# Attention's output written as f16 halves and turned by DMA into the projection, in a graph-attention and mixture-of-experts kernel

## Chip, cores and metric

The kernel runs on one core of a Trainium2 chip. The metric is device time in microseconds. Engines are named as the profile names them: PE (matrix multiplications; PEld its weight loads), DVE, ACT, POOL (GpSimd) and SP, which here only issues DMAs.

## The reference

One layer over N = 3327 nodes with D = 256 features: attention masked by a sparse adjacency matrix, 8 heads of 64, and a mixture of 8 experts, two for each node. All arrays are f32.

```python
def gnn(x, adj, Wks, Wqs, Wvs, Wo):
    keys = einsum('nj,hjk->hnk', x, Wks)
    queries = einsum('nj,hjk->hnk', x, Wqs)
    values = einsum('nj,hjk->hnk', x, Wvs)
    atts = einsum('hqk,hmk->hqm', queries, keys) / 8
    atts = softmax(atts - 1e16 * (1 - adj))
    return einsum('hqm,hmk,hko->qo', atts, values, Wo)

def ffn(x, ...):
    gate = softmax(relu(x @ gw1 + gb1) @ gw2 + gb2)
    top_w, top_idx = top_k(gate, 2)
    combine = scatter(softmax(top_w), top_idx)
    return sum(combine[:, e] * (gelu(x @ we1[e] + be1[e]) @ we2[e] + be2[e]) for e in range(8))

x = x + gnn(layernorm(x), adj, ...)
return x + ffn(layernorm(x), ...)
```

## The kernel before

Nodes are padded to 3328, 26 tiles of 128 rows or 13 chunks of 256. Where a product needs f32 accuracy, a value is split into an f16 *high half* (the rounded value) and an f16 *low half* (what is left), and a product is made of three matmuls: high by high, low by high, high by low. Every engine has its own program, and semaphores tie them together; nothing is scheduled by a tool, so the order of each engine is the order in which its code is written. The kernel has three parts.

`project` normalises x (class `Normalise`: moments of all rows, then for each chunk `centre` on DVE, `high` on ACT, `low` on DVE, and `turn`, a DMA transpose issued by SP at L160) and makes queries, keys and values on PE. SP stores each chunk's queries and keys (`store_chunk`, L254 and L256, four pairs of stores in two rounds) from the tile `qk`, which ACT fills at L331. SP, DVE, ACT and PE run over the chunks in hardware loops of two chunks (`Fori`), with the last three written out.

`attend` has 104 steps, one for each chunk of queries and head, in pairs of heads. Keys go through a step in eight groups (4, 3, 3, 3, 3, 3, 3, 4 tiles). For each group PE makes scores (L719 to L721, mask included), ACT takes the exponential twice, in f32 (L648) and as an f16 high half (L650), the low half is their difference, and PE weighs the values with both halves (L735, L737). DVE makes the low halves (L562), but for groups 1 and 3, which POOL makes (L516). Beside this DVE finds the row maximum of the step after the next in 14 blocks (L549 on PE's L698), reduces and negates it (L554, L556), and PE turns it into a row (L706) that ACT copies to `Q2` (L640) ahead of the next step's exponentials. At a step's end ACT copies PE's sum to `out_sb` (L655), DVE inverts its denominators (L567), and POOL adds the two parts (L527) and multiplies by the inverse (L530) into `att`, f32. SP stores `att` to `att_dram` once for two heads (L501), and loads queries, keys' low halves and the masks of the next chunk. SP and POOL run this as hardware loops (`over_pairs`); PE, DVE and ACT have it written out.

`mix` first multiplies attention's output by Wo. SP loads a tile of `att_dram` (L974), ACT makes its high half (L1264), DVE its low half (L1084), PE transposes both (8 transposes of 128 x 128, L1333), ACT copies the turned tile out of PSUM (L1268), PE does 12 matmuls (L1341), and DVE adds x (L1089) and takes moments (L1091). Meanwhile POOL loads the experts' weights, 512 KB at a time, and splits them into halves: high halves by a multiplication with ones (L1028, L1029), a wait, and low halves by a subtraction (L1031, L1032). Then follow the second norm with the gate's two small products, in chunks, with two buffers of normalised rows (`rows`; SP transposes them at L160 and stores them at L985); top-2 and a counting sort of the nodes by expert, mostly on DVE; the experts over sorted blocks of nodes; and the sum of each node's two results.

## Time and profile before

| | us |
|---|---|
| median of 3 runs | 2380.11 (2379.12 to 2381.13) |
| the profiled execution, its own time | 2379.3 |
| its span, first to last instruction | 2377.6 |
| busy: PE, DVE, ACT, POOL | 2109.2, 1920.0, 1769.1, 725.4 |
| mean granted clock of PE | 0.951 of full |
| project, norm and Q, K, V | 0 to 155 |
| attention | 155 to 1926 |
| projection by Wo | 1926 to 2029 |
| second norm and gate | 2029 to 2082 |
| top-2 and sort | 2082 to 2145 |
| experts, sum of results | 2145 to 2377 |

The profile is of one execution. The busy times are sums over the whole span, while the stages have different limits, so the rows below are read stage by stage. Times in the rows are us from the span's start; an operation's duration includes the time in which it has started and is held up.

### The profile page before, as it was taken

What the parts mean: (1) busy time and instruction counts of PE and PEld (TensorE: products, weight loads), DVE (VectorE), ACT (ScalarE), POOL (GpSimd) and SP (SyncE); (2) the same over time, 40 slices, a digit from 0 to 9 for tenths busy, and PEclk for the clock granted to TensorE, in tenths of its full rate; (3) what the DMA queues carried; (4) which work ended last, traced back from release to release, by engine and by line L of the source; (5) the groups of instructions that cost most, each with busy time, mean ns of one, the idle gap of its engine ahead of it and who ended that gap; (6) DMA issues with size and microseconds to landing.
All of it is one profiled execution on the core that took longest, in us unless ns stands there. A gap on an engine that the chain in (4) does not pass through costs nothing. (4 is left out here: it accounts for less than half of the span.)

```text
span 2377.6 us, 63082 instructions
## 1 busy us (share of the span) xinstructions
PE 2109.2 (89%) x23837; PEld 1718.9 (72%) x23838; DVE 1920.0 (81%) x4444; ACT 1769.1 (74%) x2572; POOL 725.4 (31%) x614
## 2 busy tenths in 40 slices
PE   3959999999999999999999999999999956517993
PEld 2636888888888888888888888888878844416882
DVE  4638999999999999999999999999999938573444
ACT  2447989898998989898998989898998843403441
POOL 3002223232322223232222323222232339105771
PEclk9978999999999999999999999999999979558997
DMA  5772233323333333332333233332332145405666
GB/s 138 177 211 64 77 97 82 99 80 86 97 84 91 83 90 85 96 91 75 99 82 98 79 87 97 84 91 79 95 83 53 29 165 182 121 0 112 152 147 212
DMA packets 190092, 240.82 MB, mean 101 GB/s; under 512 B 78752, under 2 KB 146080, under 8 KB 189600
## 3 DMA queue, kind: packets, MB, share of 16 engines
q1 hardware_dynamic: 177488, 207.87, 32.8%
q0 software_dynamic: 8832, 26.22, 3.7%
q8 instruction: 169, 2.77, 0.5%
q10 hardware_dynamic: 3536, 3.41, 0.4%
q14 instruction: 67, 0.55, 0.1%
HBM read 141.09 MB, written 29.49 MB: 72 GB/s over the span
## 5 line engine op out<-in xcount | busy, mean ns | idle before, releaser
L648 ACT ACTIVATE prob<-scores 128x768 f32<-128x768 f32 (+1 forms) x832 | 726.4, 873 | 41.3 <-PE scores L721 26.1
L719 PE MATMUL scores<-Q,K 128*128 128x256 f16 x2704 | 737.9, 273 | 0.2 <-ACT prob_hl L650 0.2
L720 PE MATMUL scores<-Q,K 128*128 128x256 f16 x2704 | 737.6, 273 | 0.0
L650 ACT ACTIVATE prob_hl<-scores 128x768 f16<-128x768 f32 (+1 forms) x832 | 730.0, 877 | 0.0
L562 DVE TENSOR_TENSOR prob_hl<-prob,prob_hl 128x768 f16<-128x768 f32 (+1 forms) x624 | 651.9, 1045 | 59.9 <-ACT prob_hl L650 59.9
L735 PE MATMUL outp<-V,prob_hl 128*128 128x129 f16 x5408 | 586.8, 222 | 3.8 <-DVE prob_hl L562 2.1
L737 PE MATMUL outp<-V,prob_hl 128*128 128x65 f16 x5408 | 563.9, 194 | 0.0
L549 DVE CUSTOM_DVE_ANT_0 ring<-ring,mask 128x512 f32<-128x512 f32 (+1 forms) x784 | 499.0, 672 | 64.2 <-PE ring L698 58.0
L735 PEld LDWEIGHTS outp<-V,prob_hl 128*128 128x128 f16 x5408 | 487.9, 97 | 39.2 <-POOL prob_hl L516 9.5
L698 PE MATMUL ring<-K,Q 128*128 128x512 f16 (+1 forms) x1456 | 476.9, 370 | 39.2 <-ACTq L665 24.5
L737 PEld LDWEIGHTS outp<-V,prob_hl 128*128 128x128 f16 x5408 | 483.2, 98 | 7.1
L549 DVE CUSTOM_DVE_ANT_0 ring<-ring,spare 128x512 f32<-128x512 f32 (+1 forms) x672 | 427.7, 673 | 37.0 <-PE ring L698 32.0
L527 POOL TENSOR_TENSOR out_sb<-out_sb 128x128 f32<-128x128 f32 x104 | 106.1, 1020 | 1031.3 <-ACT out_sb L655 1031.3
L516 POOL TENSOR_TENSOR prob_hl<-prob,prob_hl 128x768 f16<-128x768 f32 x208 | 345.4, 1661 | 239.0 <-ACT prob_hl L650 236.6
L721 PE MATMUL scores<-mask,identb 128*128 128x256 bf16 x1456 | 397.5, 273 | 0.0
L721 PE MATMUL scores<-spare,identb 128*128 128x256 bf16 x1248 | 340.4, 273 | 0.0
L720 PEld LDWEIGHTS scores<-Q,K 128*128 128x128 f16 x2704 | 264.5, 98 | 95.7
L719 PEld LDWEIGHTS scores<-Q,K 128*128 128x128 f16 x2704 | 264.6, 98 | 46.8 <-ACT prob_hl L650 0.7
L698 PEld LDWEIGHTS ring<-K,Q 128*128 128x128 f16 x1456 | 126.7, 97 | 141.5 <-DVE blockmax L549 104.5
L549 DVE DVE_READ_ACCUMULATOR2_ANT blockmax<- 128x1 f32 x1456 | 207.6, 143 | 0.0
L721 PEld LDWEIGHTS scores<-mask,identb 128*128 128x128 bf16 x1456 | 142.3, 98 | 16.8
L721 PEld LDWEIGHTS scores<-spare,identb 128*128 128x128 bf16 x1248 | 121.9, 98 | 14.4
(181 smaller groups left out, 1960.0 us busy)
## 6 DMA issues: line engine op xcount, KB each, us to landing
K<-K SPq DMA_DIRECT2D x104, 416.0 KB, 4.0
stage<-in_adj SPq DMA_DIRECT2D x97, 416.0 KB, 3.3
stage<-in_adj_t SPq DMA_DIRECT2D x97, 416.0 KB, 4.3
stage<-in_we POOLq DMA_DIRECT2D x16, 512.0 KB, 5.1
q_dram<-qk SPq DMA_DIRECT2D x52, 128.0 KB, 2.4
K<-qk SPq DMA_DIRECT2D x52, 128.0 KB, 2.5
Q<-q_dram SPq DMA_DIRECT2D x104, 64.0 KB, 3.3
att_dram<-att SPq DMA_DIRECT2D x52, 128.0 KB, 2.2
```

Of the source, the lines that this page charges most:

```text
L516: g.tensor_tensor(prob_hl[:, i, LO, 0:cols], prob[:, i, 0:cols], prob_hl[:, i, HI, 0:cols], ALU.subtract).then_inc(pool_lo_done, 1)
L527: g.tensor_tensor(o[:, :, 0:DK], o[:, :, 0:DK], o[:, :, DK + 1:VW], ALU.add).then_inc(att_sum, 1)
L549: v.tensor_tensor_reduce(r, r, masks[parity][:, 0, bass.ds(tile * N + kb * MAXCOLS, cols)], 1.0, -3e38, ALU.add, ALU.max, blockmax[:, tile ...
L562: v.tensor_tensor(prob_hl[:, g % 2, LO, 0:cols], prob[:, g % 2, 0:cols], prob_hl[:, g % 2, HI, 0:cols], ALU.subtract).then_inc(lo_done, 1)
L648: a.activation(prob[:, g % 2, 0:cols], scores[:, g % 2, 0:cols], ACT.Exp)
L650: a.activation(prob_hl[:, g % 2, HI, 0:cols], scores[:, g % 2, 0:cols], ACT.Exp).then_inc(probs_done, 1)
L698: pe.matmul(ring[:, b % 2, 0:cols], Q[:, parity, h, tile * P:(tile + 1) * P], K[:, h, kb * MAXCOLS:kb * MAXCOLS + cols], start=True, stop= ...
L719: pe.matmul(o, K[:, h, t * P:(t + 1) * P], Q[:, parity, h, :], start=True, stop=False)
L720: pe.matmul(o, K2[:, u, t * P:(t + 1) * P], Q2[:, u, :], start=False, stop=False)
L721: last = pe.matmul(o, identb[:, :], masks[parity][:, 1, t * C:(t + 1) * C], start=False, stop=True)
L735: pe.matmul(outp[:, u, tile, 0:VW], prob_hl[:, g % 2, HI, at], V[:, t, h, :], start=(t == 0 and tile == 0), stop=False, skip_group_check=True)
L737: last = pe.matmul(outp[:, u, tile, 0:DK + 1], prob_hl[:, g % 2, LO, at], V[:, t, h, 0:DK + 1], start=False, stop=(t == TILES - 1), skip_g ...
```

## The change

Attention's output leaves `attend` as two f16 halves. POOL's work on it (`scale_out`) now comes one step later, behind the two low halves of the next step, and has four operations; `att_dram` has rows of 2 KB, all high halves and then all low halves of a node. In `mix`, 13 DMA transposes of 256 x 1024 bring it from DRAM straight into the layout that the matmuls want, six of them in flight; PE's transposes, ACT's copies and DVE's low halves there are gone. The experts' weights come from the host as one array in 105 pieces; POOL splits one piece of 158 columns in each step of attention (`halve_weights`), SP loads the pieces and stores the halves to `w_dram`, and four DMAs on ACT's queue load all of them behind the gate. The small loads of `mix` and x (now in three pieces) are issued from ACT. The second norm has four `rows` buffers in place of two, and a buffer's transpose and store share one semaphore. SP and POOL in `attend`, all engines in `project` and the gate are written out without hardware loops.

```diff
+X_LOADS = ((0, 3), (3, 8), (8, CHUNKS))
+TURNED = 6
+EXPERT = KT * HID + MT * D
+W_PIECE = -(-E * EXPERT // (CHUNKS * H))
+ROWS = 4
...
 def by_twos(eng, body):
-    with eng.Fori(0, CHUNKS // 2) as two:
+    for two in range(CHUNKS // 2):
...
     def high(self, a, c, i):
+        r = c % self.buffers
         a.wait_ge(self.s["xn"], c * 2 + 2)
-        a.wait_ge(self.turned_in[i], (c - i) * 8 + 16)
-        if self.rows_stored:
-            a.wait_ge(self.rows_stored[i], (c - i) * 8 + 16)
-        a.activation(self.xh[:, i], self.xn[:, i], ACT.Copy).then_inc(self.s["xh"], 1)
+        a.wait_ge(self.turned_in[r], self.landings * (c // self.buffers + 1))
+        a.activation(self.xh[:, r], self.xn[:, i], ACT.Copy).then_inc(self.s["xh"], 1)
...
-            with sp.Fori(0, TURNS) as two:
+            for two in range(TURNS):
...
+def over_ahead(eng, prepare, use, ahead=2):
+    for c in range(ahead):
         for part in prepare:
-            part(c, i)
...
+            part(c, c % 2)
+    for c in range(CHUNKS):
+        n = c + ahead
+        use(c, c % 2, [lambda part=part: part(n, n % 2) for part in prepare] if n < CHUNKS else [])
...
-        att = sb("att", [P, 2, 2 * DK], F32)
+        att = sb("att", [P, 2, 2, 2 * DK], F16)
...
+            def load_weights(s):
+                sp.dma_start(w32[:, :], w_all[s]).then_inc(w_in, 16)
...
+                    sp.wait_ge(w_halves, s * 2 + 2)
+                    sp.dma_start(w_dram[:, :, bass.ds(s * W_PIECE, W_PIECE)], w16[:, :, :]).then_inc(w_stored, 16)
+                    load_weights(s + 1)
+                    if u == 0 and step:
+                        store_att(*divmod(step // 2 - 1, PAIRS))
...
-            def pair_of_steps(step, c, pair, parity, nxt, last):
-                for u in range(2):
-                    s = step + u
-                    for group in POOL_GROUPS:
-                        low_half(s, group)
-                    o = out_sb[:, u]
...
-                    g.tensor_tensor(o[:, :, 0:DK], o[:, :, 0:DK], o[:, :, DK + 1:VW], ALU.add).then_inc(att_sum, 1)
...
-                    g.tensor_tensor(att[:, :, u * DK:(u + 1) * DK], o[:, :, 0:DK],
-                                    inv[:, u, :].unsqueeze(2).to_broadcast([P, 2, DK]), ALU.mult).then_inc(att_done, 1)
+            def scale_out(s):
...
+                g.wait_ge(out_copied, s + 3)
+                g.tensor_tensor(o[:, :, 0:DK], o[:, :, 0:DK], o[:, :, DK + 1:VW], ALU.add).then_inc(out_chain, 1)
+                g.wait_ge(out_chain, s * 3 + 1)
+                g.wait_ge(inv_done, s + 1)
+                g.wait_ge(stored, (s - u) * 16 + 32)
+                over_dims = inv[:, u, :].unsqueeze(2).to_broadcast([P, 2, DK])
+                g.tensor_tensor(att[:, HI, :, u * DK:(u + 1) * DK], o[:, :, 0:DK], over_dims, ALU.mult).then_inc(out_chain, 1)
+                g.tensor_tensor(o[:, :, DK + 1:VW], o[:, :, 0:DK], over_dims, ALU.mult).then_inc(out_chain, 1)
+                g.wait_ge(out_chain, s * 3 + 3)
+                g.tensor_tensor(att[:, LO, :, u * DK:(u + 1) * DK], o[:, :, DK + 1:VW],
+                                att[:, HI, :, u * DK:(u + 1) * DK], ALU.subtract).then_inc(att_done, 1)
+
+            def halve_weights(s):
+                g.wait_ge(w_in, 16 * (s + 1))
+                if s:
+                    g.wait_ge(w_stored, 16 * s)
+                g.tensor_copy(w16[:, HI, :], w32[:, :]).then_inc(w_halves, 1)
+                g.wait_ge(w_halves, s * 2 + 1)
+                g.tensor_tensor(w16[:, LO, :], w32[:, :], w16[:, HI, :], ALU.subtract).then_inc(w_halves, 1)
...
+            for s in range(CHUNKS * H):
+                for group in POOL_GROUPS:
+                    low_half(s, group)
+                if s:
+                    scale_out(s - 1)
+                halve_weights(s)
+            scale_out(CHUNKS * H - 1)
...
+            for c in range(CHUNKS):
+                if c >= TURNED:
+                    sp.wait_ge(proj_done, 2 * (c - TURNED) + 2)
+                sp.dma_start_transpose(attT_in[:, c % TURNED], att_dram[c].rearrange("t p a d -> (t p) (a d)")).then_inc(att_in[c % TURNED], 16)
...
+            for (first, end), loaded in zip(X_LOADS, x_in):
+                v.wait_ge(loaded, 16)
+                for t in range(2 * first, 2 * end):
+                    v.wait_ge(proj_done, t + 1)
+                    v.tensor_tensor(x1[:, t, :], proj[:, t % 2, 0:D], x1[:, t, :], ALU.add).then_inc(x1_done, 1)
...
+            for w, first in ((w1, 0), (w2, E * KT * HID)):
+                for part in (HI, LO):
+                    a.dma_start(w[:, part].rearrange("p e k n -> p (e k n)"),
+                                w_dram[:, part, first:first + E * KT * HID]).then_inc(w_loaded, 16)
...
+            for t in range(TILES):
+                c, u = divmod(t, 2)
+                pe.wait_ge(att_in[c % TURNED], 16 * (c // TURNED + 1))
+                if t >= 2:
+                    pe.wait_ge(x1_done, t - 1)
                 for n, (ap, wp, k) in enumerate((ap, wp, k) for k in range(AT) for ap, wp in TERMS):
...
+                    last = pe.matmul(proj[:, u, 0:D], attT_in[:, c % TURNED, ap * AT + k, u * P:(u + 1) * P], wo[:, wp, k, :],
...
-            pe.wait_ge(w_split, E)
+            pe.wait_ge(w_loaded, 64)
```

On POOL, in one step of attention, before:

```order
L516 TENSOR_TENSOR prob_hl<-prob,prob_hl 128x768 [waits probs_done]
L515 REGISTER_ALU
L516 TENSOR_TENSOR prob_hl<-prob,prob_hl 128x768 [waits probs_done]
L525 REGISTER_ALU
L527 TENSOR_TENSOR out_sb<-out_sb 128x2x64 [waits stored,out_copied]
L528 REGISTER_ALU
L530 TENSOR_TENSOR att<-out_sb,inv 128x2x64 [waits inv_done,att_sum]
```

and now (`w` are the weight pieces `w32` and `w16`):

```order
L527 TENSOR_TENSOR prob_hl<-prob,prob_hl 128x768 [waits probs_done] x2
L534 TENSOR_TENSOR out_sb<-out_sb 128x2x64 [waits out_copied]
L539 TENSOR_TENSOR att<-out_sb,inv 128x2x64 [waits stored,inv_done,out_chain]
L540 TENSOR_TENSOR out_sb<-out_sb,inv 128x2x64
L542 TENSOR_TENSOR att<-out_sb,att 128x2x64 [waits out_chain]
L549 CAST w<-w 128x158 [waits w_stored,w_in]
L551 TENSOR_TENSOR w<-w 128x158 [waits w_halves]
```

Before, the add and the multiplication stood behind a step's low halves and waited for that step's end, ahead of the next step's low halves; now they are the previous step's, and six operations follow each second low half.

On PE, a tile at the start of the projection, before:

```order
L1333 MATMUL hid_ps<-identm,hid_hl 128x128 [waits att_lo]
L1333 MATMUL hid_ps<-identm,hid_hl 128x128 x7
L1338 REGISTER_ALU
L1341 MATMUL proj<-smallw,attT 128x256 [waits att_t]
L1341 MATMUL proj<-smallw,attT 128x256 x11
L1329 REGISTER_ALU
```

and now (`xT` holds the turned attention output, `att_in1` is a buffer's DMA transpose):

```order
L1296 MATMUL proj<-smallw,xT 128x256 [waits att_in0,small_lo]
L1296 MATMUL proj<-smallw,xT 128x256 x11
L1296 MATMUL proj<-smallw,xT 128x256 [waits att_in0]
L1296 MATMUL proj<-smallw,xT 128x256 x11
L1296 MATMUL proj<-smallw,xT 128x256 [waits x1_done,att_in1]
```

The eight transposes of a tile, which waited for DVE's low half, are gone, and the 12 matmuls wait for a DMA.

On SP, one chunk of the project stage, before:

```order
L160 ISA [waits norm_xl]
L160 DMA_TRANSPOSE xT<-rows 128x8x128
L252 ISA
L254 ISA [waits qk_free]
L254 DMA q_dram<-qk 64x2x512
L256 ISA
L256 DMA K<-qk 64x4x256
```

and now:

```order
L168 DMA_TRANSPOSE xT<-rows 128x8x128 [waits norm_xl]
L260 DMA q_dram<-qk 64x2x512 [waits qk_free]
L262 DMA K<-qk 64x4x256
L260 DMA q_dram<-qk 64x2x512
L262 DMA K<-qk 64x4x256
```

The instructions between the DMAs, which compute addresses and waits of the loop, are gone.

## Rows read from the trace of the kernel before

**Rows 1.** Busy time by stage: length, engines' busy us, PEclk, DMA share, GB/s

```profile
155.00:1926.00 1771.00, 1726.45 (x20592) 1408.17 (x20592) 1589.26 (x3902) 1561.38 (x2179) 490.23 (x418) 0.99 0.31 85
...
1935.00:2029.00 94.00, 58.39 (x520) 46.39 (x520) 67.94 (x78) 30.39 (x51) 75.80 (x50) 0.85 0.58 199
...
2041.00:2082.00 41.00, 24.57 (x234) 19.33 (x234) 20.05 (x57) 22.58 (x64) 0.00 (x0) 0.50 0.63 154
2082.00:2145.00 63.00, 10.38 (x82) 8.23 (x80) 48.64 (x65) 1.73 (x4) 0.10 (x1) 0.55 0.00 0
```

**Rows 2.** Timeline of ACT, one step of attention: start, us, engine, line, operation

```profile
1016.80 0.87 ACT L650 ACTIVATE prob_hl<-scores 128x768 f16<-128x768 f32 x1
```

**Rows 3.** Timeline of DVE, the same step

```profile
1017.77 0.95 DVE L562 TENSOR_TENSOR prob_hl<-prob,prob_hl 128x768 f16<-128x768 f32 x1
...
1019.36 0.17 DVE L556 TENSOR_SCALAR neg<-rowmax 128x2 f16<-128x2 f32 x1
```

**Rows 4.** Timeline of POOL, the same step, and the end of attention

```profile
1015.46 1.65 POOL L516 TENSOR_TENSOR prob_hl<-prob,prob_hl 128x768 f16<-128x768 f32 x1 [1.93 <-ACT prob_hl L650]
...
1922.93 0.41 POOL L527 TENSOR_TENSOR out_sb<-out_sb 128x128 f32<-128x128 f32 x1 [8.53 <-ACT out_sb L655]
1923.41 0.40 POOL L530 TENSOR_TENSOR att<-out_sb,inv 128x128 f32<-128x128 f32 x1
```

**Rows 5.** Timeline of DVE, projection

```profile
1948.14 0.69 DVE L1084 TENSOR_TENSOR hid_hl<-hid,hid_hl 128x512 f16<-128x512 f32 x1 [12.50 <-ACT hid_hl L1264]
...
1961.25 4.68 DVE L1084 TENSOR_TENSOR hid_hl<-hid,hid_hl 128x512 f16<-128x512 f32 x1
...
1966.81 1.66 DVE L1084 TENSOR_TENSOR hid_hl<-hid,hid_hl 128x512 f16<-128x512 f32 x1
```

**Rows 6.** Timeline of POOL, projection

```profile
1961.07 0.54 POOL L1039 DMA_DIRECT2D stage<-in_we  x1
1961.63 1.91 POOL L1028 TENSOR_TENSOR w<-stage,one 128x1024 f32 x1
1963.48 1.89 POOL L1029 TENSOR_TENSOR w<-stage,one 128x1024 f32 x1
```

**Rows 7.** Timeline of SP's queue, project stage: in the loop, and behind it

```profile
88.35 0.62 SPq L254 DMA_DIRECT2D q_dram<-qk  x1
...
89.99 0.61 SPq L254 DMA_DIRECT2D q_dram<-qk  x1
...
132.46 0.68 SPq L254 DMA_DIRECT2D q_dram<-qk  x1
...
133.85 0.62 SPq L254 DMA_DIRECT2D q_dram<-qk  x1
```

**Rows 8.** Timeline of PE, projection at full clock and gate at half

```profile
2003.76 1.47 PE L1341 MATMUL proj<-smallw,attT 128*128 128x256 f16 x12
...
2057.55 1.46 PE L1358 MATMUL proj<-xT,smallw 128*128 x12
```

**Rows 9.** Timeline of SP's queue, gate stage

```profile
2057.19 1.24 SPq L160 DMA_TRANSPOSE xT<-above  x1
...
2060.17 1.24 SPq L160 DMA_TRANSPOSE xT<-above  x1
```

**Rows 10.** Busy time in a window, projection's loads (columns as rows 1)

```profile
1935.00:1950.00 15.00, 5.19 (x38) 4.19 (x39) 2.36 (x6) 2.27 (x5) 3.00 (x7) 0.61 1.07 377
```

**Rows 11.** Timeline of DVE, the end of the projection

```profile
2029.02 1.32 DVE L111 TENSOR_TENSOR work<-stats 128x26 f32<-128x26 f32 x1
2030.27 2.15 DVE L112 TENSOR_TENSOR work<-stats 128x26 f32<-128x26 f32 x1
2032.34 0.19 DVE L113 TENSOR_TENSOR work<-stats 128x26 f32<-128x26 f32 x1
...
2035.06 0.74 DVE L144 TENSOR_SCALAR above<-x,moments,rstd 128x256 f32<-128x256 f32 x2 [0.21 <-DVEq L135]
```

**Rows 12.** Waits of ACT's line L331, project stage: releaser, idle us, times

```profile
  DMA K<-qk: 28.1, 20
```

More of the change, by code:

```diff
@@ L102, in moments_of @@
             v.wait_ge(sem, 16)
-            with v.Fori(first, end) as c:
+            for c in range(first, end):
                 for u in range(2):
@@ L792, in _, with mix @@
             written_out(pair_of_steps)
[L795 removed]
+def mix(nc, x, att_dram, xn_dram, y_dram, table_values, w_o, gw1, gb1, gw2, gb2, w_dram, be1, be2, before, out):
     with ExitStack() as ctx:
@@ L949, in over_tiles @@
         def over_tiles(engine, body):
-            with engine.Fori(0, CHUNKS - 1) as c:
+            for c in range(CHUNKS - 1):
                 for u in range(2):
```

237 lines of the change are left out of this document (74 added, 163 removed).

## The prediction

> **What bounds the kernel now.** I read the busy time by stage first [rows 1]. Attention is 1771 of the 2377.6 us: PE is busy 1726 of them, DVE 1589, ACT 1561, POOL only 490. With 13 chunks of queries by 8 heads it has 104 steps of 17 us, and three engines are nearly full in each, so what is put on POOL is cheap only if it keeps out of their way. The projection stage (1935 to 2029) is the reverse: PE 58 of 94 us, and DVE and POOL at 68 and 76. Second, the timelines of a middle step engine by engine, which show where a step has slack; third, the same of the projection.
>
> A step turns on this chain: the last exponential of group 4 on ACT (L650, ends at 1017.67) [rows 2], DVE's low half of that group (L562, 1017.77 to 1018.72), the last block of the row maximum, the negated maximum (L556, 1019.36 to 1019.53) [rows 3], PE's turn of that row, then ACT's copy and next exponentials. L556 ends 0.81 us behind the end of L562, and PE finds it without a visible pause, so I take **no slack** behind this L562: what delays it is paid in every step.
>
> **Attention, POOL.** Before, POOL does low halves g1 and g3 (1.65 each) [rows 4], and the add and multiply of the step before (L527, L530; 0.41 and 0.40 when alone, 0.48 from start to start) lie ahead of g1. The change moves them behind g3 and makes of them four operations: add, HI = o·inv, o·inv once more, LO = their difference; then come a cast of 158 columns and a subtraction for the weights. Low half g3 ends at 1017.11; L562 of group 4 comes 0.66 later [rows 3, 4]. By then the new chain is at: add 0 to 0.41, HI 0.48 to 0.88, o·inv (no wait between the two) 0.88 to about 1.25. So L562 arrives **inside HI**.
>
> Whether that costs is shown in the projection, where DVE's L1084, a subtraction of two SBUF tensors like L562, meets POOL's weight split. Alone it takes 0.69; beside POOL 1.66 to 4.68 [rows 5]: the two engines shut each other out. At 1961.25 it came while POOL issued a DMA, 0.38 ahead of POOL's first multiply L1028, yet it ended only at 1965.93, 0.56 behind the end of the second, L1029 (1965.37) [rows 6]. So a waiting DVE operation lost **again** to a multiply that follows another with no wait, and got in at the next place, where POOL has a semaphore to wait for. L1028 to L1029, a broadcast multiply behind a broadcast multiply, is the form of HI and o·inv.
>
> Case A goes by that: L562 gets in at 1.25, ends, as L1084 did, some 0.14 short of its own 0.95 later, at 2.06 instead of 1.61: +0.4, of which I take 0.33 on PE's row turn, since the turn has a few hundredths of slack and the chain could start 0.05 sooner. One step in eight mends masks on DVE and comes later than the chain: 91 steps x 0.33 = **+30 us**. If L562 gets in between the two multiplies, it ends near 0.88 + 0.81 = 1.69: +0.08 less the slack, 0 to +4 us, taken as +2 (case B). The low half g1 now starts up to 0.1 sooner; nothing waits for that. LO, cast and subtraction come behind the L562 of group 4 and can meet that of group 5 (1019.43 on); it has other work of DVE around it, and I price it at nothing, with the cover gone at the 0.3 a step that case A costs too.
>
> The Trainium skill, "SBUF — State Buffer", section "SBUF: two separate sides", says that the pair of ports DVE shares with GpSimd is an exclusive lock, held by whichever starts first for that whole instruction. By that rule L562 would wait for HI alone, so it speaks for case B; it says nothing on who is next, and the lost second turn at L1029 is why I don't go by it.
>
> **Attention, SP and memory.** Each step adds an 80 KB load and an 80 KB store, each pair of steps one more store of attention's output. SP waits for the split weights before these; the next step's loads of K2, Q2 and masks queue behind, and are wanted a good part of a step later. DMA share is 0.31 here [rows 1]; two loads and stores more leave it below 0.4. Nothing, 0 to +5. **At its end** two POOL operations more (0.4 each) and a second store's issue (0.62, as SP's L254 [rows 7]) stand ahead of mix: **+1.5**.
>
> **Projection.** Now tiles come at 3 to 5 us because PE's transposes wait for L1084 and that for POOL. All of that is gone. Left are 13 DMA transposes of 512 KB, the loads, 12 matmuls a tile, and two DVE operations of 0.4. PE's 12 matmuls take 1.47 from first start to last end at the full 2.4 GHz [rows 8], so 26 tiles at most 38; at 1.2 GHz as many of half the columns take 1.46, so 26 tiles some 66 to 75. I take the clock as mixed (mean 0.85 of full in this stage [rows 1]), with PE behind the DMA.
> The price of a 512 KB transpose from DRAM isn't in the trace. Those of the gate stage, 256 KB from SBUF, take 1.24 of SP's time to issue [rows 9], so 2.48 for twice the tiles; DMA's share of 0.63 over 41 us [rows 1] for about 25 transfers of 256 KB says 1.03 each, so at least 2.1 for 512 KB. Ends: 2.1 and, if DRAM halves the pace, 5.2; I take 2.6, nearest to the issue row: 13 x 2.6 = 34 us. The loads (x, biases, w_o, tables: 5.1 MB) at the 377 GB/s of [rows 10] take 13.5. 47.5 us of transfers from about 1928.5 end near 1976; 4 for the last chunk and 5 for gaps give 1985 against 2029.02 [rows 11]: -44. The first two of the norm's small operations, L111 and L112, took 1.32 and 2.15 beside POOL where others of their shape take 0.2 (L113) [rows 11]: -3. Together **-47**; ends -18 (5.2 a transpose) and -56 (2.1, no gaps); at the low clock all through some -29.
>
> The Trainium skill, "DMA: Bandwidth & Descriptors", section "Latency and other measured facts", gives a DMA transpose 261 GB/s, an estimate of 2.0 us for 512 KB; the sum would be 8 us lower by it. No run here shows one of that size from DRAM.
>
> **Gate and experts.** Thirteen chunks took 41 us [rows 1], 3.15 each; where PE doesn't wait for a transpose the pace is 2.98 [rows 9]. Four buffers take that wait away, 13 x 0.17 = 2.2, but four chunks are prepared first: **-2** (-5 to +2). What is late next is the chain PE, ACT, DVE within a chunk. The clock was low all through [rows 1], and I leave it so. The 8.4 MB of split weights are loaded during the sort (2082 to 2145), where DMA share is 0.00 [rows 1]; at 377 GB/s they take 22 us of its 63, so nothing; if that cover were gone, 22. Their four issues on ACT, behind the gate and ahead of its exponentials: **+0.5** (0 to +2).
>
> **Project.** SP's pair of stores goes out every 1.64 us in the loop (88.35 to 89.99) and every 1.39 where code is already written out (132.46 to 133.85) [rows 7]. Two pairs a chunk: 0.5 sooner. ACT's copy L331 waits for these stores 20 times, 28.1 us in all [rows 12], so it counts: 11 chunks, **-5** (0 to -10).
>
> **Sum**, on the profiled execution's 2379.3 us, 0.8 below the median of the runs: -5 + 30 + 1.5 - 47 - 2 + 0.5 = -22, so **2357 us**.
>
> **The rivals.** *B, DVE gets in between the two multiplies.* +2 in place of +30: 2329 us. For it: waits are short here, POOL's operations last 0.4 and not 1.9. Against: the lost turn at L1029 [rows 5, 6].
> *C, the lock is kept through the semaphore gaps too.* L562 waits for LO as well (1.65) and ends at 2.46, +0.85 a step; through cast and subtraction (some 2.4) 1.6. At 0.85 x 91 = 77 the time is 2404, at 1.6 it is 2473: **slower**. All else saves 52, so it decides from 0.57 us a step. Against it: L1084 did get in at the gap behind L1029.
> *D, DRAM transposes take 5.2.* The projection gives 18, not 47: with A's attention 2386, slower by a little; with B's 2358. For it: the source is rows of 2 KB in DRAM, which no transpose before read; against it, the gate's transposes are paced by issue rather than data.
>
> **How the numbers follow.** A 0.46, B 0.33, C 0.11, D 0.10 (0.06 with A's attention, 0.04 with B's). The likeliest gives 2357. The range is 2320 to 2380: its low end is B with 9 more from project and projection, its high end A at the low clock (2375) and a little of D; C, most of D at 2386 and thin tails are left out, 2 in 10. A measurement of this kernel tells 0.2%, 4.8 us, from no change. Faster by more: A but for its tail, B and a part of D, 0.81; within: 0.05; slower: C and the rest of D, 0.14.
>
> **What would show it.** In A the attention stage is 28 to 34 us longer, L562 of group 4 lasts about 1.4 where it lasted 0.95, and ends some 0.7 to 0.8 behind POOL's second multiply; in B it ends behind the first; in C behind LO or later. The projection has no L1084 and no weight split, PE waits for DMA, and the first centring (L144, at 2035.06 before [rows 11]) comes 47 us nearer to attention's end. Wrong would be: attention unchanged (slack that I didn't see), PE and not DMA as the bound of the projection, or a wait for weights ahead of the experts.

## The result, and the profile after

The changed kernel takes 2327.39 us (median of 4 runs, 2324.87 to 2330.45), the kernel before 2380.62 in the same runs: a ratio of 0.9774, 95% interval 0.9757 to 0.9792, so faster by 53 us. The forecast was 2357, a gain of 23: the direction and the range (2320 to 2380) held, the size did not. The time is rival B's (2329).

The profiled execution took 2328.55 us, its span 2326.2. I cut both spans at the same six instructions: ACT's table load for the first exponential (L648, now L675; the exponential itself starts 3.9 us behind it before, 4.5 after), the end of the last exponential, mix's first DMA, the first centring of the second norm, the gate's first exponential, POOL's first indirect load.

| stretch | before | after | change | forecast |
|---|---|---|---|---|
| project, to that table load | 188.0 | 182.9 | -5.1 | -5 |
| attention, to the last exponential | 1731.9 | 1733.9 | +1.9 | +30 |
| from there to mix's first DMA | 6.5 | 7.4 | +0.9 | +1.5 |
| projection, to the first centring | 108.6 | 59.0 | -49.6 | -47 |
| gate, to its exponential | 48.3 | 47.6 | -0.7 | -1.5 |
| top-2 and sort, to the first indirect load | 61.5 | 62.9 | +1.3 | 0 |
| experts and sum | 232.7 | 232.5 | -0.2 | 0 |

One term is wrong by 28 us; the others by 2.6 at most, 1.4 on balance. A single trace tells the first stretch to some 2 us only: where that stage is as before, the table load starts at 187.9 to 190.0 in six traces, and where it is as in the change, at 182.9 to 185.2 in eleven. The busy time by stage after the change (window, length, PE, PEld, DVE, ACT and POOL busy us, PEclk, DMA share, GB/s):

```profile
150.00:1922.00 1772.00, 1728.23 (x20592) 1415.80 (x20592) 1617.24 (x3902) 1560.93 (x2179) 710.07 (x834) 0.99 0.35 95
...
1930.00:1985.00 55.00, 39.31 (x312) 32.61 (x312) 26.93 (x69) 3.41 (x4) 0.00 (x0) 0.84 0.88 202
1985.00:2030.00 45.00, 23.36 (x234) 18.74 (x234) 23.50 (x66) 22.33 (x65) 0.00 (x0) 0.50 0.72 164
2030.00:2093.00 63.00, 11.06 (x79) 8.59 (x79) 47.49 (x62) 1.72 (x4) 0.00 (x0) 0.55 0.29 125
```

Against [rows 1], POOL has 220 us more to do in attention, DVE's busy time there is 28 us longer, and the stage is as long as before. The projection has no POOL work, and DMA share is 0.88 where it was 0.58.

The timeline of POOL in a step of attention after the change (L527 is the second low half, L534 the add, L539 HI, L540 o·inv, L542 LO), to be read against [rows 4]:

```profile
1011.59 1.65 POOL L527 TENSOR_TENSOR prob_hl<-prob,prob_hl 128x768 f16<-128x768 f32 x1 [2.03 <-ACT prob_hl L677]
1013.19 0.41 POOL L534 TENSOR_TENSOR out_sb<-out_sb 128x128 f32<-128x128 f32 x1
1013.68 0.40 POOL L539 TENSOR_TENSOR att<-out_sb,inv 128x128 f16<-128x128 f32 x1
1014.04 1.11 POOL L540 TENSOR_TENSOR out_sb<-out_sb,inv 128x128 f32<-128x128 f32 x1
1015.23 0.42 POOL L542 TENSOR_TENSOR att<-out_sb,att 128x128 f16<-128x128 f32 x1
```

and of DVE (L589 is the low half of group 4, L583 the negated maximum), against [rows 3]:

```profile
1013.86 1.03 DVE L589 TENSOR_TENSOR prob_hl<-prob,prob_hl 128x768 f16<-128x768 f32 x1
...
1015.53 0.17 DVE L583 TENSOR_SCALAR neg<-rowmax 128x2 f16<-128x2 f32 x1
1015.61 1.11 DVE L589 TENSOR_TENSOR prob_hl<-prob,prob_hl 128x768 f16<-128x768 f32 x1
```

L589 comes at 1013.86, while HI runs (1013.68 to 1014.08), 0.62 behind the end of POOL's low half. It lasts 1.03, not 0.95, and ends at 1014.89, 0.81 behind HI. **POOL's o·inv is the one that waits**: 1.11 us where L539, the same product with an f16 result, takes 0.40. In the trace L589 is waiting when HI ends in 83 steps; it got in ahead of o·inv in all 83.

In the projection, PE after the change:

```profile
1933.37 5.30 PE L1296 MATMUL proj<-smallw,xT 128*128 128x256 f16 x24 [14.08 <-DVE smallw L1056]
1940.73 2.79 PE L1296 MATMUL proj<-smallw,xT 128*128 128x256 f16 x24 [2.06 <-DMA xT<-att_dram]
1948.04 31.22 PE L1296 MATMUL proj<-smallw,xT 128*128 128x256 f16 x264 [4.51 <-DMA xT<-att_dram]
```

and the first of the norm's small operations (L118) and the first centring (L151) on DVE, against L111 and L144 of [rows 11]:

```profile
1980.21 0.20 DVE L118 TENSOR_TENSOR work<-stats 128x26 f32<-128x26 f32 x1
...
1983.17 0.73 DVE L151 TENSOR_SCALAR above<-x,moments,rstd 128x256 f32<-128x256 f32 x2 [0.23 <-DVEq L142]
```

PE waits 14.08 us for the halves of the small weights, then 2.06 and 4.51 for transposes, and from 1948.04 on for nothing: 264 matmuls in 31.2 us, 1.42 a tile at a mean granted clock of 0.93 of full, and 1.31 a tile from 1955 on, where it is 1.00. DVE then sits idle for 0.42 of each tile, waiting for PE. So the transfers and the small weights bound the stage up to the third chunk, and PE from there.

### The profile page after: what moved, and what is told of

Its sections match the earlier page's. It is cut to its first block and busy times, and to the rows that moved or that the text cites. A ratio compares the mean times of both kernels' runs of the same rounds, so it can differ in the third digit from the quotient of the medians.

```text
span 2326.2 us, 60003 instructions
## 1 busy us (share of the span) xinstructions
PE 2089.8 (90%) x23629; PEld 1712.3 (74%) x23630; DVE 1898.4 (82%) x4418; ACT 1738.0 (75%) x2519; POOL 866.8 (37%) x981
## 5 line engine op out<-in xcount | busy, mean ns | idle before, releaser
L675 ACT ACTIVATE prob<-scores 128x768 f32<-128x768 f32 (+1 forms) x832 | 727.0, 874 | 39.6 <-PE scores L748 23.9
L527 POOL TENSOR_TENSOR prob_hl<-prob,prob_hl 128x768 f16<-128x768 f32 x208 | 344.1, 1654 | 1031.9 <-ACT prob_hl L677 1031.9
L589 DVE TENSOR_TENSOR prob_hl<-prob,prob_hl 128x768 f16<-128x768 f32 (+1 forms) x624 | 673.3, 1079 | 58.3 <-ACT prob_hl L677 56.6
L762 PE MATMUL outp<-V,prob_hl 128*128 128x129 f16 x5408 | 585.4, 221 | 2.9 <-DVE prob_hl L589 2.1
L725 PE MATMUL ring<-K,Q 128*128 128x512 f16 (+1 forms) x1456 | 482.7, 370 | 37.8 <-ACTq L692 24.4
L762 PEld LDWEIGHTS outp<-V,prob_hl 128*128 128x128 f16 x5408 | 490.2, 97 | 25.9 <-DVE prob_hl L589 3.4
L1028 POOL DMA_INDIRECT stage<-xn_dram,source_i x68 | 70.5, 1037 | 189.3 <-DVEq L1180 168.9
```

Of the source, the lines that this page charges most:

```text
L527: g.tensor_tensor(prob_hl[:, i, LO, 0:cols], prob[:, i, 0:cols], prob_hl[:, i, HI, 0:cols], ALU.subtract).then_inc(pool_lo_done, 1)
L589: v.tensor_tensor(prob_hl[:, g % 2, LO, 0:cols], prob[:, g % 2, 0:cols], prob_hl[:, g % 2, HI, 0:cols], ALU.subtract).then_inc(lo_done, 1)
L675: a.activation(prob[:, g % 2, 0:cols], scores[:, g % 2, 0:cols], ACT.Exp)
L725: pe.matmul(ring[:, b % 2, 0:cols], Q[:, parity, h, tile * P:(tile + 1) * P], K[:, h, kb * MAXCOLS:kb * MAXCOLS + cols], start=True, stop= ...
L762: pe.matmul(outp[:, u, tile, 0:VW], prob_hl[:, g % 2, HI, at], V[:, t, h, :], start=(t == 0 and tile == 0), stop=False, skip_group_check=True)
L1028: g.indirect_dma_start(taken[n % TAKEN][:, h, :], None, xn_dram[:, :], bass.IndirectOffsetOnAxis(ap=source_i[:, n * 2 + h:n * 2 + h + 1], ...
```

## Experiments

The theory was now: a step has next to no slack behind the low half of group 4 (as forecast), but a waiting DVE operation gets the ports at the end of whatever POOL operation is on, so HI alone is paid. The rival: it is held as long as the forecast said, but a step has slack that hides it. And a question stood open: why L1084 lost in the projection [rows 5, 6].

**Does a step have slack?** One more multiplication of 256 columns ahead of HI:

```diff
+                g.tensor_tensor(held[:, :, :, :], o[:, :, 0:DK].unsqueeze(1).to_broadcast(for_both),
+                                inv[:, u, :].unsqueeze(1).unsqueeze(3).to_broadcast(for_both), ALU.mult)
                 g.tensor_tensor(att[:, HI, :, u * DK:(u + 1) * DK], o[:, :, 0:DK], over_dims, ALU.mult).then_inc(out_chain, 1)
```

> The changed kernel with one more multiplication on POOL, 128 x 256 into a scratch tile, between the add and HI; its result isn't used. DVE's low half of group 4 then comes 0.66 us behind POOL's second low half while that operation runs (about 0.48 to 1.15) and can start at about 1.15, where in the change it starts at about 0.88. Theory 1 (no slack behind that low half, as the prediction had it): 0.27 to 0.30 us in seven of eight steps, +25 to +28 us, 2352 to 2356 us. Theory 2 (a step has some tenths of slack there, and that is why the forecast of +30 failed): 0 to +8 us, 2325 to 2335 us.

Measured: 2346.52 us (2345.33 to 2347.43), 19 over the change. POOL (L541 is the added operation, L543 HI) and DVE (L593 group 4, L587 the negated maximum) in one step:

```profile
1005.95 0.62 POOL L541 TENSOR_TENSOR held<-out_sb,inv 128x256 f16<-128x256 f32 x1
1006.53 1.12 POOL L543 TENSOR_TENSOR att<-out_sb,inv 128x128 f16<-128x128 f32 x1
```

```profile
1006.09 1.30 DVE L593 TENSOR_TENSOR prob_hl<-prob,prob_hl 128x768 f16<-128x768 f32 x1
...
1008.02 0.17 DVE L587 TENSOR_SCALAR neg<-rowmax 128x2 f16<-128x2 f32 x1
```

L593 gets in behind the added operation (1006.57), and now HI waits. In the median step L593 ends 1.88 behind POOL's low half where the change has 1.66, 0.22 later, and a step takes 16.693 where it took 16.517, 0.18 more. So four fifths of a delay are paid; the 0.03 that the change itself adds (1.66 against 1.63) is not. The slack is some 0.04 us. That is theory 1, though the time lies between the two ranges: the delay came out smaller than the 0.27 to 0.30 expected, and a fifth of it is not paid.

**Does the place on POOL matter?** The four operations ahead of the low halves, where two had been:

```diff
             for s in range(CHUNKS * H):
+                if s:
+                    scale_out(s - 1)
                 for group in POOL_GROUPS:
                     low_half(s, group)
-                if s:
-                    scale_out(s - 1)
                 halve_weights(s)
```

> The changed kernel with one edit: the four operations on attention's output stand ahead of POOL's two low halves again, where the two stood before. Theory 1 (place matters, since a step has no slack): add, HI and o*inv come behind DVE's low half of group 0 (L562 before, 1009.97 to 1011.19) and end, with LO, some 1.7 us later, so the low half of group 1 starts about 0.9 us later than before (1011.89) and ends near 1014.4; ACT's exponential of group 3, which writes over that group's buffer, began at 1013.85, so ACT would wait some 0.5 us in each step: about +50 us against the change, 2375 to 2385 us. Theory 2 (place on POOL is indifferent): attention as in the change, 2323 to 2331 us.

Measured: 2398.25 us (2396.34 to 2399.05), 71 over the change and slower than the kernel before (ratio 1.0069, 1.0053 to 1.0086). A step is 0.80 longer. Who waited for POOL's low halves of a step (us, times), here:

```profile
  PEld outp L762: 103.5, 104
  PE outp L762: 74.4, 103
  ACT prob L675: 57.3, 103
```

and in the change:

```profile
  PEld outp L762: 1.2, 2
  PE outp L762: 0.6, 1
  ACT prob L675: 0.4, 1
```

Theory 1, and 13 us more than its range: PE (L762) waits as well, 0.7 in each of 103 steps, where two steps had waited. Moving the work behind the low halves is what lets four operations cost nothing where two had stood.

**Why did L1084 lose?** Two variants of the kernel before change POOL's split. In the first, high halves are the weights added to themselves; in the second, each multiplication is cut in two.

```diff
-                g.tensor_tensor(w1[:, HI, e], stage1[:, u], one[:, :].unsqueeze(2).to_broadcast([P, KT, HID]), ALU.mult)
+                g.tensor_tensor(w1[:, HI, e], stage1[:, u], stage1[:, u], ALU.add)
```

> The kernel before with L1028 and L1029 as the sum of the staged weights with themselves, so that POOL reads two whole tensors and no single element over and over. High halves are then twice the weights and low halves their negatives, which no duration depends on. Theory F (form: a multiplication by one broadcast element keeps the ports for the operation behind it): DVE's L1084 now gets in behind L1028, and none lasts over about 2.9 us; the 4.1 to 4.7 us cases are gone. Theory W (waiting: a DVE operation that has waited over some 1.2 us misses its turn): L1084 still loses at L1028 to L1029, cases of 4.2 to 5 us stay.

```diff
+                for k in range(KT):
+                    g.tensor_tensor(w1[:, HI, e, k], stage1[:, u, k], one[:, :].to_broadcast([P, HID]), ALU.mult)
```

> The kernel before with L1028 and L1029 each cut into two multiplications of 512 columns, by the same broadcast element. Theory F (form): L1084 loses at each of the four, the cases of 4.1 to 4.8 us stay. Theory W (waiting): the first piece ends 1 us sooner, L1084 has waited under 1.2 us by then and gets in; cases over 3 us are gone. The time as before, 2370 to 2382 us, by either.

Measured: 2383.47 and 2383.19 us. DVE's subtraction in the kernel before, with the added weights and with the halves (shortest, median, longest in ns):

```profile
L1084 DVE TENSOR_TENSOR hid_hl<-hid,hid_hl x26: 673/1633/4685, 1934.4 to 2023.0; 128x512 f16<-128x512 f32 x26
```

```profile
L1084 DVE TENSOR_TENSOR hid_hl<-hid,hid_hl x26: 673/1663/4716, 1937.2 to 2027.8; 128x512 f16<-128x512 f32 x26
```

```profile
L1088 DVE TENSOR_TENSOR hid_hl<-hid,hid_hl x26: 675/1560/4955, 1934.2 to 2023.3; 128x512 f16<-128x512 f32 x26
```

The longest case stays in both. With halves, POOL (L1043 issues a load, L1029 and L1031 are the four pieces) and DVE:

```profile
1961.40 0.54 POOL L1043 DMA_DIRECT2D stage<-in_we  x1
1961.95 2.04 POOL L1029 TENSOR_TENSOR w<-stage,one 128x512 f32 x2
1963.95 2.03 POOL L1031 TENSOR_TENSOR w<-stage,one 128x512 f32 x2
```

```profile
1961.74 4.79 DVE L1088 TENSOR_TENSOR hid_hl<-hid,hid_hl 128x512 f16<-128x512 f32 x1 [0.17 <-ACT hid_hl L1268]
```

It comes at 1961.74 and ends at 1966.53, 0.55 behind the fourth piece (1965.98), so it lost at three ends, the first 1.26 us behind its start; a case that came at 2018.10 lost at an end 0.88 behind its start. With the added weights one case waited only 0.55 us for the end of L1028 and lost too. Form (theory F), length and waiting time (theory W) are out. What the losing cases have in common is a load issued by POOL right ahead: in all of them the first multiplication starts 0.02 us behind the end of an issue. The last split has no issue ahead of it, and with the added weights DVE's subtraction got in between its L1028 and L1029.

**POOL's own loads taken away**, in the kernel before:

```diff
                     g.wait_ge(w_split, two * 2 + u + 1)
-                    g.dma_start(stage1[:, u], we1[two * 2 + u + 2]).then_inc(stage_in[u], 16)
-                    g.dma_start(stage2[:, u], we2[two * 2 + u + 2]).then_inc(stage_in[u], 16)
```

> The kernel before, without the twelve loads that POOL issues between the splits of the experts' weights; the first two experts' weights are split over and over, so the experts' results aren't the reference's. POOL's chain in the projection is then L1028, L1029, wait, L1031, L1032, wait, with no DMA issue in it. Theory D (a DMA issue right ahead of the first operation is what makes a waiting DVE operation lose until POOL's next wait): L1084 now gets in behind L1028 as it does behind L1031, and none lasts over 2.6 us. Theory N (something else in that pair): cases of 3.5 to 4.7 us stay.

Measured: 2370.91 us. The subtraction (now L1082), and one meeting of it with L1028 and L1029:

```profile
L1082 DVE TENSOR_TENSOR hid_hl<-hid,hid_hl x26: 673/1314/1727, 1936.5 to 2006.5; 128x512 f16<-128x512 f32 x26
```

```profile
1961.49 2.11 POOL L1028 TENSOR_TENSOR w<-stage,one 128x1024 f32 x1 [0.19 <-POOL w L1032]
1963.57 2.34 POOL L1029 TENSOR_TENSOR w<-stage,one 128x1024 f32 x1
```

```profile
1962.73 1.42 DVE L1082 TENSOR_TENSOR hid_hl<-hid,hid_hl 128x512 f16<-128x512 f32 x1
```

L1082 comes at 1962.73, L1028 ends at 1963.60, L1082 at 1964.15, and L1029 is the one that waits (2.34). It did so all five times that it waited at that end; with the loads, in the kernel before, it lost five of five. Up to L111 the stage is 19 us shorter (83.7 after mix's first DMA, against 102.6). Up to the first centring it is 10 us shorter, since the norm's small operations now meet POOL's splits (L115 takes 1.99, L117 2.10), and the whole kernel 9. So POOL's loads are part of the cause of the lost turn. Seven more kernels asked what about them: five put loads on POOL into attention of the changed kernel, two edit the split of the kernel before.

First, in the change, SP's load of the weights' next piece made by POOL, right ahead of HI:

> The changed kernel with the load of the next weight piece issued by POOL, between the waits and HI, in place of SP. Theory D (the DMA issue): the low half of group 4 comes while POOL issues (about 0.48 to 1.05 us behind POOL's second low half) and loses to HI and to o*inv, ends near 2.6 where it ends at 1.66 in the change: 0.8 to 0.95 in seven of eight steps, +70 to +90 us, about 2400 to 2418 us. Theory N: it gets in behind the issue or behind HI, ends at 1.9 to 2.3, +12 to +50 us, 2340 to 2378 us.

```diff
+                    g.dma_start(w32[:, :], w_all[s + 1]).then_inc(w_in_pool, 16)
                 g.tensor_tensor(att[:, HI, :, u * DK:(u + 1) * DK], o[:, :, 0:DK], over_dims, ALU.mult).then_inc(out_chain, 1)
```

Measured: 2340.13 us (2339.98 to 2340.28), 13 over the change. POOL (L538 the issue, L539 HI) and DVE:

```profile
1017.60 0.58 POOL L538 DMA_DIRECT2D w<-in_w_all  x1 [0.30 <-POOL out_sb L531]
1018.21 0.55 POOL L539 TENSOR_TENSOR att<-out_sb,inv 128x128 f16<-128x128 f32 x1
```

```profile
1017.55 0.96 DVE L589 TENSOR_TENSOR prob_hl<-prob,prob_hl 128x768 f16<-128x768 f32 x1
```

DVE comes at 1017.55, 0.05 ahead of the issue, goes through it in its plain 0.96, and HI waits for it. So the median step does not test theory D, whose operation comes during the issue. In twelve of the eighth steps, which mend masks, it does, 0.49 to 0.50 behind the issue's start:

```profile
313.74 0.58 POOL L538 DMA_DIRECT2D w<-in_w_all  x1 [0.30 <-POOL out_sb L531]
314.34 0.41 POOL L539 TENSOR_TENSOR att<-out_sb,inv 128x128 f16<-128x128 f32 x1
```

```profile
314.24 1.33 DVE L589 TENSOR_TENSOR prob_hl<-prob,prob_hl 128x768 f16<-128x768 f32 x1
```

There it waits for HI, though HI starts 0.10 behind it, and ends 0.82 to 0.83 behind HI, while o·inv waits for it, in all twelve. Of theory D the first lost turn is there and the second is not, so theory D as I had put it is out. Against the change's trace, attention's steps are 6.7 us longer in all, 2.9 of that in the eighth steps, and the end takes 13.2 to mix's first DMA for 7.4: POOL's DRAIN instruction, behind its last operations, lasts 8.96 where it lasted 0.53.

Two issues of half a piece each, ahead of the add:

> The changed kernel with the next weight piece loaded by POOL in two halves, both issued right behind its second low half and ahead of the add, so that DVE's low half of group 4 (0.62 to 0.76 us behind that) comes during the second issue, as L1084 did in the kernel before. Theory D (an operation of DVE that comes during the second of two issues, or during the operation dispatched behind it, is kept out until POOL's next wait): it can start at the end of the add, about 1.5, and ends near 2.3 where it ends at 1.66 in the change; 0.5 to 0.6 in seven of eight steps, +45 to +55 us, 2370 to 2385 us. Theory E (an issue doesn't keep DVE out at all, as with the single issue): it ends at 1.6 and the time is 2328 to 2345 us, as with the single issue.

```diff
+                    for part in range(2):
+                        half = slice(part * W_PIECE // 2, (part + 1) * W_PIECE // 2)
+                        g.dma_start(w32[:, half], w_all[s + 1][:, half]).then_inc(w_in_pool, 16)
                 g.tensor_tensor(o[:, :, 0:DK], o[:, :, 0:DK], o[:, :, DK + 1:VW], ALU.add).then_inc(out_chain, 1)
```

Measured: 2339.95 us; the low half of group 4 ends at 1.58 in the median step. In 89 steps it comes during the second issue, 0.05 to 0.21 behind its start, and does not wait for the add: theory E, for this place.

Two issues ahead of the add, of loads with rows of 4 KB:

> The changed kernel with two loads of 512 KB (rows of 4 KB, from DRAM to DRAM, nothing uses them) issued by POOL behind its second low half and ahead of the add, as large as those of the kernel before. Theory S (size: an issue of 4 KB rows keeps DVE out until POOL's next wait, one of 0.3 or 0.6 KB rows doesn't): DVE's low half of group 4 ends near 2.3 us behind POOL's second low half, where it ended at 1.58 with the small issues; +0.5 a step, 2375 to 2395 us. Theory L (not the size but the loop of the projection, where the next operation is dispatched by registers while the issue runs): it ends at 1.6, 2335 to 2350 us.

```diff
+                for part in range(2):
+                    g.dma_start(scratch[part], w_by_rows[:, part * 1024:(part + 1) * 1024]).then_inc(copied, 16)
```

The reverse, in the projection of the kernel before: the loads cut to rows of 0.3 KB.

> The kernel before, with each of POOL's twelve later loads cut down to 79 columns (rows of 316 bytes), the splits as they were, so that most weights stay those of the first two experts and the experts' results aren't the reference's. Theory S (size): DVE's L1084 gets in between L1028 and L1029 and none lasts over 2.6 us, as without the loads. Theory L (the loop and its dispatch): cases of 3.5 to 4.7 us stay.

```diff
-                    g.dma_start(stage1[:, u], we1[two * 2 + u + 2]).then_inc(stage_in[u], 16)
+                    g.dma_start(stage1[:, u, 0, 0:79], we1[two * 2 + u + 2][:, 0, 0:79]).then_inc(stage_in[u], 16)
```

Measured: 2341.37 us with the large issues, the low half again at 1.58; 2379.16 us with the small ones in the projection, and there

```profile
L1084 DVE TENSOR_TENSOR hid_hl<-hid,hid_hl x26: 675/1663/4742, 1935.6 to 2021.1; 128x512 f16<-128x512 f32 x26
```

so size alone is not it. Then POOL's hardware loop of the kernel before, written out:

> The kernel before with POOL's loop over the experts' weights written out, loads and splits as they were. Theory L (the hardware loop: the next operation is dispatched with registers while the issue runs): DVE's L1084 gets in between L1028 and L1029 wherever it waits there, none lasts over 2.6 us. Theory P (what follows the two issues: a pair of operations with no wait between them): cases of 3.5 to 4.7 us stay.

```diff
-            with g.Fori(0, E // 2 - 1) as two:
+            for two in range(E // 2 - 1):
```

Measured: 2378.44 us, and the long cases stay:

```profile
L1084 DVE TENSOR_TENSOR hid_hl<-hid,hid_hl x26: 673/1662/4279, 1935.6 to 2024.0; 128x512 f16<-128x512 f32 x26
```

Then, in the change, the whole sequence of the projection: two issues and two multiplications of 256 columns behind each other, ahead of the add (the issues as above):

> The kernel with two small issues in attention, and behind them two broadcast multiplications of 256 columns with no wait between them (their results aren't used), then the add: issue, issue, multiply, multiply, as in the projection of the kernel before, but written out. Theory L: DVE's low half of group 4 comes during the second issue and gets in at once, ends at 1.6 us behind POOL's second low half; what is added on POOL costs little, 2338 to 2350 us. Theory P: it is kept out until POOL's wait behind the add, ends near 3.5, over 1 us more in each step, above 2430 us.

```diff
+                for part in range(2):
+                    g.tensor_tensor(held[:, part], inv[:, u, :].unsqueeze(2).unsqueeze(3).to_broadcast(for_all),
+                                    inv[:, u, :].unsqueeze(2).unsqueeze(3).to_broadcast(for_all), ALU.mult)
```

Measured: 2365.11 us, the low half at 1.58 in the median. In 80 steps it came 0.06 to 0.16 behind the second issue's start and ran at once, so that the multiplications met no waiting operation. In nine it came 0.18 to 0.21 behind that start, waited for the first multiplication (1.79 to 1.83 us in all) and got in ahead of the second. The time, 38 us over the change, lies above theory L's 2338 to 2350; I put that down to the longer chain on POOL and did not follow it. The last edits this kernel: one issue in place of two, so that the multiplications stand where DVE comes:

> As the kernel with two issues and two multiplications, but with one issue (the whole weight piece), so that POOL is at its first multiplication (about 0.55 to 1.17 us behind its second low half) when DVE's low half of group 4 comes, and the next multiplication and the add follow with no wait. Theory Q (an operation of DVE that comes during the first operation behind an issue is kept out until POOL's next wait; one that comes during the issue itself is not): it gets in behind the add, ends near 2.95 where it ends at 1.66 in the change; about 1.1 in seven of eight steps, 2430 to 2480 us. Theory R (in attention it gets in at the first end of a POOL operation whatever is ahead): it ends at 2.0, 2350 to 2380 us.

```diff
-                    for part in range(2):
-                        half = slice(part * W_PIECE // 2, (part + 1) * W_PIECE // 2)
-                        g.dma_start(w32[:, half], w_all[s + 1][:, half]).then_inc(w_in_pool, 16)
+                    g.dma_start(w32[:, :], w_all[s + 1]).then_inc(w_in_pool, 16)
```

Measured: 2394.36 us, between the two ranges. POOL (L535 the issue, L538 the two multiplications, in one row) and DVE:

```profile
1025.27 0.58 POOL L535 DMA_DIRECT2D w<-in_w_all  x1
1025.88 1.97 POOL L538 TENSOR_TENSOR held<-inv 128x256 f16<-128x256 f32 x2
```

```profile
1025.94 1.44 DVE L595 TENSOR_TENSOR prob_hl<-prob,prob_hl 128x768 f16<-128x768 f32 x1
```

L595 comes 0.06 behind the first multiplication's start (1025.88 to 1026.50), ends at 1027.38, 0.88 behind its end, and the second is held up (1.97 for two that take 0.62 each). So theory R on the turn: it got in at the first end, 89 times of 89. The step is 0.67 longer for a low half that ends 0.39 later, more than the group 4 delay explains; what else the longer chain costs I didn't follow.

**The other terms.** SP's loop in the project stage, put back:

```diff
-            for two in range(TURNS):
+            with sp.Fori(0, TURNS) as two:
```

> The changed kernel with SP's part of the project stage in a hardware loop again, all else written out. Theory 1 (SP's pace of issue is what the written-out stage gained): the first exponential of attention at 187 to 188.5 us, as before (188.0), where the change has 182.9. Theory 2 (another engine's loop, PE's or ACT's): 183 to 185.

Measured: 2333.81 us, the table load of the first exponential at 190.9. SP's stores of one pair start 1.58 apart in it (before: 1.64 [rows 7]):

```profile
86.67 0.64 SPq L260 DMA_DIRECT2D q_dram<-qk  x1
...
88.25 0.61 SPq L260 DMA_DIRECT2D q_dram<-qk  x1
```

and 1.27 apart in the change:

```profile
133.45 0.58 SPq L260 DMA_DIRECT2D q_dram<-qk  x1
...
134.72 0.63 SPq L260 DMA_DIRECT2D q_dram<-qk  x1
```

In the median pair it is 1.31. Theory 1: with SP's loop alone put back the gain of the project stage is gone. It overshoots the expected 188.5 by 2.4, and the highest of the six traces with that stage as before by 0.9, which I did not follow. Then two buffers in the gate stage:

```diff
-ROWS = 4
+ROWS = 2
```

> The changed kernel with two buffers of normalised rows in the gate stage, as before. Theory 1 (the four buffers take away PE's wait for transposes): from the first centring to the gate's exponential 48 to 50 us where the change has 47.6. Theory 2 (the pace is the chain PE, ACT, DVE either way): 46 to 47.5, since two chunks fewer are prepared first.

Measured: 2330.47 us, 50.0 us for the gate: theory 1, 2.4 us. In the change PE starts a chunk every 2.95 (L1304), the pace of [rows 9] without a wait:

```profile
1997.52 1.44 PE L1304 MATMUL proj<-xT,smallw 128*128 128x128 f16 x12
...
2000.47 1.44 PE L1304 MATMUL proj<-xT,smallw 128*128 128x128 f16 x12
```

**Later loads.** The loads that the projection does not need at once, put later:

```diff
+            load_x(0)
             a.wait_ge(small_in, 48)
...
+            a.wait_ge(proj_done, 1)
+            load_x(1)
+            a.wait_ge(proj_done, 8)
+            load_x(2)
...
+            a.wait_ge(proj_done, 20)
+            a.dma_start(tables[:, :], table_values).then_inc(tables_in, 16)
```

> The changed kernel with x's second and third piece issued on ACT behind the first and eighth tile of the projection, and tables, be1, be2 and the triangle behind the twentieth. Theory 1 (up to the third chunk the projection waits for transposes that share the DMA engines with these 3.8 MB): the third chunk lands some 5 to 8 us sooner, and since PE then runs without a wait the stage ends 4 to 7 us sooner: 2320 to 2324 us. Theory 2 (the start is set by the weights of w_o and by the transposes' own pace): 0 to -2, 2325 to 2328 us.

Measured: 2323.18 us (2321.75 to 2324.87; 0.9760 of the kernel before, 0.9744 to 0.9776), 4 under the change; the intervals of the two ratios overlap. PE in the projection:

```profile
1933.61 18.63 PE L1305 MATMUL proj<-smallw,xT 128*128 128x256 f16 x144 [14.09 <-DVE smallw L1056]
1953.16 2.79 PE L1305 MATMUL proj<-smallw,xT 128*128 128x256 f16 x24 [0.92 <-DMA xT<-att_dram]
1958.52 17.56 PE L1305 MATMUL proj<-smallw,xT 128*128 128x256 f16 x144 [2.56 <-DMA xT<-att_dram]
```

The waits of 2.06 and 4.51 are gone from the first six chunks, 0.92 and 2.56 are left later, and the first centring comes 55.6 us behind mix's first DMA, not 59.0. Theory 1, at 3.4 us for the 4 to 7 expected. On top of it, w_o turned into halves ahead of the gate's weights:

```diff
+            a.wait_ge(wo_in, 16)
+            a.activation(smallw[:, HI, 0:AT * D], small32[:, 0:AT * D], ACT.Copy).then_inc(small_hi, 1)
+            a.wait_ge(small_in, 32)
+            a.activation(smallw[:, HI, AT * D:], small32[:, AT * D:], ACT.Copy).then_inc(small_hi, 1)
```

> The kernel with late loads, and w_o turned into halves ahead of the two gate weights, so that the projection's first matmul needs only w_o. Theory 1 (the late start of PE still costs): first matmul 2 us sooner, 1 to 2 us in all, 2321 to 2322 us. Theory 2 (the stage is bound by its transfers, 13 transposes of about 2.4 us and x): 2322 to 2324 us, as with late loads alone.

Measured: 2326.59 us (2325.89 to 2327.03), so no gain: 3 over late loads alone, and above both ranges. PE's first matmul now waits for the first transpose, and starts no sooner behind mix's first DMA (9.5 us, 9.3 with late loads alone):

```profile
1934.51 9.56 PE L1309 MATMUL proj<-smallw,xT 128*128 128x256 f16 x72 [14.34 <-DMA xT<-att_dram]
```

## Why the prediction was right or wrong

- **What bounds the kernel**: right. Attention's step has a slack of some 0.04 us behind the low half of group 4; a delay of 0.22 cost 0.18 a step.
- **Attention, POOL: wrong, at one step**, "a waiting DVE operation lost **again** to a multiply that follows another with no wait", from which case A took 1.25 for the low half's start. In its place: it starts at HI's end, 83 times of 83, ends 0.03 later than before, and that lies within the slack. The price was about right, 0.33 of a delay of 0.4 in the forecast and 0.18 of 0.22 measured; what was wrong is whose turn it is. Attention came out unchanged, one of the prediction's signs of being wrong, but not for the reason given beside it: the slack was as small as forecast. The trace of before had the opposite case too: at 1966.81 [rows 5] L1084 got in between L1031 and L1032, which also follow each other with no wait. I let the look of the operations (multiplication by a broadcast element) decide between the two cases, and the runs show that form had no part in it. The loss at L1029 needs POOL's own loads ahead, which attention has not in the change.
- **Group 5's low half**, priced at nothing: it does meet the cast, and lasts 1.11 in the median step for 0.95. The step is as long as before, so the price of nothing was right.
- **The rule of the Trainium skill**, "SBUF — State Buffer", section "SBUF: two separate sides", on the lock held for one whole instruction: by it the time was rival B's, 2329 against 2327.39 measured, and the change's trace agrees with it in attention (83 of 83). The projection's traces with POOL's loads do not, nor do the 21 steps of attention in which DVE came during an issue of POOL's and waited for an operation that started after it; the measurement stands there.
- **Attention, SP and memory**: right; DMA share rose from 0.31 to 0.35, and no engine of the chain waits for it. Its end cost 0.9, not 1.5.
- **Projection**: -49.6 for -47, by parts: up to the norm's first small operation 56.0 us behind mix's first DMA, where it had been 102.6, so 46.5 for 44; the small operations 3.1 us, for 3. A transpose of 512 KB cost SP 2.36 to issue in the median, for 2.6, and the first four, beside the loads, 3.7 to 7.8. That PE would stay behind the DMA was right for three chunks of thirteen only; behind them it is PE at 1.3 to 1.4 us a tile, the other sign of being wrong that came. That the stage comes to the forecast time all the same is luck. Two ends of the forecast's sum do not add up: 5.2 a transpose gives -13, or -18 without the gaps, and 2.1 without gaps gives -59, not -56.
- **Gate**: -0.7 for -1.5. The four buffers are worth 2.4 against two, but with all else as in the change; the longer preparation and the four issues take most of it back. The 8.4 MB land during the sort, as forecast. The sort is 1.3 longer, which I had not foreseen and did not follow.
- **Project**: -5.1 for -5, for the reason given, within the 2 us that one trace tells.

What stays open is why POOL's loads keep DVE out in the projection. Form and length of the operations, size of the loads, the time waited and the hardware loop are excluded, each by itself. In attention a load ahead cost DVE one turn at most, and in some steps only (21 of 292 in which it came during an issue); what tells these from the others, and what adds the second lost turn of the projection, no run shows.

## What to carry to other kernels

When two cases in a trace contradict each other on who waits for whom, count both and look at what stands ahead of each; an operation that looks alike is no reason to take the one. Where a step has no slack, work for POOL goes into the stretch in which its results are wanted last: the same four operations cost 2 us behind the low halves and 71 more ahead of them. And a POOL that loads and splits beside DVE's two-input operations is dear: without the loads alone the projection was 19 us shorter up to the norm's first small operation. The change took that work out together with PE's transposes and DVE's low halves, for 49.6 us in all, which no run divides.

## What the runs showed of the hardware that I had not expected

- POOL and DVE exclude each other for one operation at a time in attention, and an operation of POOL that was dispatched with no wait behind the one before still gives way to DVE's (1.11 us for 0.40).
- A subtraction of DVE that comes in attention while POOL issues a load mostly runs through it (0.96 us, as without it), with rows of 0.3, 0.6 or 4 KB; in 21 of 292 cases it waits for the operation of POOL behind the issue, which starts after it (1.33 us and more). In the projection the same kind of issue, followed by the split, holds it up to 4.68 us, over two operations of POOL, and over four where these are cut in two (4.79).
- After a hardware loop on SP was written out, a pair of stores went out every 1.31 us in the median for 1.59 inside it.
